# A mixture, scan, attention and expert block: the first group's sum over states is split between GpSimd and TensorE, and the instruction list is replaced

## What was changed

For the groups in `half_y`, which is group 0 alone, the second half of the state sum (columns 512 to 1023 of a `chain` slot) no longer goes through GpSimd. TensorE multiplies it with the 128 x 128 identity, in float32, and lets the 16 products add up in `ffn_sum`. GpSimd adds the first half alone. At the end VectorE adds `ffn_sum` to the second half of `y_sum` (which holds the skip term) ahead of the product with the gate. TensorE issues the product of state s right behind the `c` product of state s + 1, and that of state 15 in `att.end`. A `chain` slot is now free when GpSimd's and TensorE's part are both done, and the first expert sum waits for VectorE's reading of the bank. In the list, `mix.m0/0` and `mix.m1/0` (gate chunks) now stand ahead of `mix.cwA/0` (the transposes of the routing weights), and the rest of the list is another order of the same items, in all groups.

```diff
-    set.mix mix.xT/0 mix.lgA/0 mix.router/0 mix.cwA/0 mix.m0/0 mix.w0/0 mix.m1/0 mix.m2/0 mix.m3/0 mix.w1/0 mix.w2/0
+    set.mix mix.xT/0 mix.lgA/0 mix.router/0 mix.m0/0 mix.m1/0 mix.cwA/0 mix.m2/0 mix.w0/0 mix.m3/0 mix.w1/0 mix.w2/0
...
-    scan.c15/0 scan.a15/0 scan.h15/0 scan.r15/0 mix.w2/2 pre.sp/1 pre.du/1 att.end/0 scan.b0/1 mix.m3/2 scan.skip/1
-    scan.c0/1 mix.w3/2 scan.b1/1 scan.a0/1 att.op/0 att.norm/0 scan.h0/1 scan.r0/1 mix.m4/2 att.xn2T/0 att.q0/0
...
+    scan.r15/0 pre.sp/1 att.end/0 scan.rows/1 pre.du/1 scan.b0/1 mix.w1/2 scan.a0/1 mix.m3/2 att.op/0 scan.c0/1
+    mix.w2/2 att.norm/0 scan.skip/1 mix.w3/2 scan.b1/1 scan.h0/1 att.mask/0 scan.r0/1 mix.m4/2 att.xn2T/0 att.q0/0
...
+        half_y = [0]
+        pe_y = Steps(sem("pe_y"), [(g, f"y{s}") for g in half_y for s in range(NS)])
+        dve_y = Steps(sem("dve_y"), [(g, "sum") for g in half_y])
...
+                    if k >= 3 and g in half_y:
+                        pool.wait_ge(*pe_y.at(f"y{k - 3}", g))
+                    elif k < 3 and g - 1 in half_y:
+                        pool.wait_ge(*pe_y.at(f"y{NS - 3 + k}", g - 1))
...
-                    pool.tensor_tensor(y_sum[:], y_sum[:], chain_slot(s, g),
+                    n = T if g in half_y else 2 * T
+                    pool.tensor_tensor(y_sum[:, 0:n], y_sum[:, 0:n], chain_slot(s, g)[:, 0:n],
                                        ALU.add).then_inc(*pool_scan.done(f"y{s}", g))
...
+                    if g in half_y:
+                        dve.wait_ge(*pe_y.at(f"y{NS - 1}", g))
+                        dve.tensor_tensor(y_sum[:, T:], ffn_sum[:], y_sum[:, T:], ALU.add).then_inc(*dve_y.done("sum", g))
+                        dve.wait_ge(*dve_y.at("sum", g))
                     dve.tensor_tensor(res, res, y_sum[:], ALU.mult).then_inc(*dve_att.done("yg", g))
...
+                    if s and g in half_y:
+                        add_y(s - 1, g)
+
+            def add_y(s, g):
+                pe.wait_ge(*dve_scan.at(f"read{s}", g))
+                pe.matmul(ffn_sum[:], ident[:], chain_slot(s, g)[:, T:], start=(s == 0), stop=(s == NS - 1),
+                          skip_group_check=True).then_inc(*pe_y.done(f"y{s}", g))
+
             def att(item, g, claim):
-                if item == "op":
+                if item == "end":
+                    if g in half_y:
+                        add_y(NS - 1, g)
+                elif item == "op":
...
                     else:
                         pe.wait_ge(*dve_set.at("eb"))
+                        pe.wait_ge(*dve_y.at("sum", 0))
```

More of the change, by code:

```diff
@@ L86 @@
[L86 to L95, removed]
@@ L96 @@
[L96 to L129, removed]
-    scan.h1/4 att.V3/2 mix.m3/5 att.W3/2 att.xn2T/3 ffn.norm/2 scan.c1/4 scan.r1/4 scan.a2/4 mix.m4/5 mix.xT/6
@@ L141 @@
-    pre.sp/5 scan.r12/4 scan.a13/4 scan.b15/4 scan.h13/4 ffn.e13/2 mix.m0/6 scan.a14/4 scan.c13/4 scan.r13/4 att.W1/3
-    scan.h14/4 att.V2/3 scan.rows/5 mix.m1/6 scan.c14/4 scan.a15/4 scan.r14/4 mix.m2/6 att.T3/3 scan.h15/4 mix.cwA/6
-    scan.c15/4 scan.r15/4 ffn.e14/2 mix.w0/6 mix.w1/6 pre.r0/5 ffn.acc14/2 pre.du/5 att.end/4 ffn.fin/2 mix.m3/6
-    mix.w2/6 scan.b0/5 att.mask/4 scan.a0/5 scan.b1/5 scan.h0/5 att.W2/3 att.op/4 att.V3/3 scan.c0/5 att.norm/4
-    mix.w3/6 scan.skip/5 scan.b2/5 att.W3/3 att.xn2T/4 ffn.norm/3 scan.r0/5 mix.m4/6 scan.a1/5 att.q0/4 scan.h1/5
@@ L156 @@
-    scan.h12/5 scan.r12/5 scan.b14/5 pre.su0/6 ffn.e13/3 pre.su1/6 scan.a13/5 pre.bc/6 scan.h13/5 att.V1/4 scan.c13/5
-    pre.d/6 att.N3/4 ffn.e14/3 pre.sp/6 scan.b15/5 att.W1/4 scan.a14/5 scan.r13/5 att.T2/4 scan.rows/6 scan.h14/5
-    scan.c14/5 scan.a15/5 scan.r14/5 ffn.acc14/3 scan.h15/5 att.V2/4 scan.c15/5 scan.r15/5 mix.m2/7 mix.w1/7 att.T3/4
-    ffn.fin/3 scan.skip/6 att.W2/4 att.end/5 pre.du/6 att.op/5 scan.b0/6 mix.w2/7 att.mask/5 att.V3/4 scan.c0/6
-    att.norm/5 scan.a0/6 att.W3/4 att.xn2T/5 ffn.norm/4 pre.r0/6 scan.h0/6 scan.b1/6 scan.r0/6 scan.b2/6 pre.r1/6
@@ L171 @@
-    scan.b14/6 pre.su1/7 ffn.e11/4 scan.a13/6 scan.r12/6 ffn.e12/4 scan.h13/6 pre.bc/7 scan.b15/6 scan.a14/6
-    scan.c13/6 att.W1/5 att.T2/5 scan.r13/6 scan.h14/6 scan.a15/6 scan.c14/6 att.V2/5 scan.r14/6 pre.d/7 scan.c15/6
-    scan.h15/6 ffn.e13/4 scan.r15/6 ffn.e14/4 pre.sp/7 att.T3/5 pre.du/7 scan.a0/7 scan.rows/7 scan.skip/7 att.end/6
-    ffn.acc14/4 scan.b0/7 ffn.fin/4 scan.h0/7 att.W2/5 att.op/6 scan.a1/7 att.V3/5 att.norm/6 scan.c0/7 scan.b1/7
-    scan.b2/7 scan.r0/7 att.W3/5 scan.b3/7 att.xn2T/6 scan.c1/7 scan.h1/7 att.q0/6 att.q1/6 ffn.norm/5 scan.r1/7
@@ L186 @@
-    att.V2/6 scan.h14/7 scan.c14/7 scan.r14/7 scan.a15/7 scan.h15/7 att.W2/6 att.T3/6 scan.c15/7 att.V3/6 ffn.acc14/5
-    scan.r15/7 ffn.fin/5 att.end/7 att.W3/6 ffn.norm/6 att.op/7 ffn.xfT/6 att.mask/7 att.norm/7 ffn.lgD/6 ffn.z15/6
-    att.xn2T/7 att.q0/7 ffn.router/6 att.q1/7 att.q2/7 att.q3/7 att.q4/7 att.q5/7 att.q6/7 att.q7/7 att.k/7 att.v/7
-    att.S0/7 ffn.cwD/6 att.S1/7 ffn.acc-1/6 att.P0/7 ffn.e0/6 ffn.e1/6 att.N0/7 ffn.e2/6 ffn.e3/6 ffn.e4/6 att.P1/7
-    att.T0/7 att.N1/7 att.S2/7 ffn.e5/6 att.V0/7 att.T1/7 att.W0/7 att.S3/7 ffn.e6/6 att.P2/7 att.V1/7 ffn.e7/6
@@ new lines @@
+    mix.w3/0 mix.m4/0 mix.moe/0 mix.xy/0 set.scan mix.norm/0 mix.xT/1 mix.xnT/0 mix.lgA/1 pre.u0/0 pre.su0/0 pre.u1/0
+    pre.su1/0 mix.router/1 pre.bc/0 pre.d/0 pre.sp/0 pre.du/0 mix.cwA/1 mix.m0/1 scan.rows/0 scan.b0/0 mix.w0/1
+    mix.m1/1 scan.a0/0 scan.b1/0 mix.w1/1 scan.skip/0 scan.h0/0 scan.a1/0 scan.c0/0 scan.r0/0 pre.r0/0 scan.b2/0
+    scan.h1/0 mix.m2/1 scan.c1/0 scan.r1/0 mix.m3/1 scan.c2/0 scan.b3/0 scan.a2/0 scan.h2/0 mix.w2/1 scan.b4/0
+    scan.r2/0 scan.b5/0 scan.a3/0 mix.m4/1 mix.w3/1 pre.r1/0 scan.c3/0 scan.h3/0 scan.r3/0 scan.a4/0 scan.h4/0
@@ new lines @@
+    mix.moe/1 scan.c4/0 scan.a5/0 mix.xy/1 scan.b6/0 scan.r4/0 mix.norm/1 mix.xT/2 scan.h5/0 mix.lgA/2 set.last
+    mix.router/2 scan.c5/0 scan.r5/0 scan.a6/0 scan.h6/0 mix.xnT/1 scan.b7/0 scan.b8/0 pre.u0/1 scan.c6/0 scan.r6/0
+    scan.a7/0 scan.c7/0 scan.h7/0 scan.b9/0 pre.u1/1 pre.su0/1 scan.r7/0 scan.a8/0 scan.h8/0 scan.c8/0 scan.b10/0
+    scan.a9/0 scan.r8/0 scan.h9/0 mix.cwA/2 scan.a10/0 pre.r0/1 scan.c9/0 scan.b11/0 scan.r9/0 pre.su1/1 scan.b12/0
+    scan.h10/0 scan.c10/0 scan.r10/0 mix.m0/2 scan.a11/0 mix.w0/2 scan.c11/0 scan.h11/0 scan.a12/0 scan.r11/0 pre.r1/1
@@ new lines @@
+    scan.b13/0 scan.h12/0 pre.bc/1 scan.c12/0 scan.r12/0 mix.m1/2 scan.b14/0 scan.b15/0 scan.a13/0 pre.d/1 scan.c13/0
+    scan.h13/0 scan.r13/0 scan.a14/0 scan.c14/0 scan.h14/0 scan.a15/0 scan.h15/0 scan.r14/0 mix.m2/2 scan.c15/0
+    scan.r15/0 pre.sp/1 att.end/0 scan.rows/1 pre.du/1 scan.b0/1 mix.w1/2 scan.a0/1 mix.m3/2 att.op/0 scan.c0/1
+    mix.w2/2 att.norm/0 scan.skip/1 mix.w3/2 scan.b1/1 scan.h0/1 att.mask/0 scan.r0/1 mix.m4/2 att.xn2T/0 att.q0/0
+    att.q1/0 scan.c1/1 scan.a1/1 att.q2/0 mix.xT/3 att.q3/0 scan.h1/1 scan.a2/1 scan.b2/1 scan.b3/1 att.q4/0 scan.r1/1
@@ new lines @@
+    att.q5/0 scan.h2/1 scan.b4/1 scan.a3/1 att.q6/0 scan.c2/1 att.q7/0 att.k/0 scan.h3/1 scan.r2/1 att.v/0 scan.b5/1
+    att.S0/0 scan.c3/1 scan.r3/1 scan.a4/1 scan.b6/1 att.P0/0 scan.h4/1 scan.c4/1 scan.r4/1 att.S1/0 scan.a5/1
+    att.N0/0 scan.b7/1 scan.h5/1 mix.moe/2 scan.c5/1 scan.a6/1 scan.h6/1 att.T0/0 mix.xy/2 mix.norm/2 scan.r5/1
+    att.P1/0 scan.b8/1 att.S2/0 att.N1/0 mix.lgA/3 scan.c6/1 scan.r6/1 mix.xnT/2 scan.a7/1 att.V0/0 scan.h7/1
+    scan.b9/1 mix.m0/3 scan.a8/1 scan.c7/1 att.T1/0 scan.r7/1 scan.h8/1 att.S3/0 att.P2/0 mix.router/3 scan.b10/1
@@ new lines @@
+    scan.a9/1 att.N2/0 scan.c8/1 scan.r8/1 att.P3/0 scan.h9/1 scan.a10/1 scan.b11/1 att.W0/0 pre.u0/2 scan.c9/1
+    mix.cwA/3 scan.r9/1 scan.b12/1 scan.c10/1 pre.u1/2 scan.h10/1 scan.a11/1 pre.su0/2 scan.r10/1 pre.su1/2 scan.c11/1
+    scan.h11/1 att.V1/0 scan.r11/1 mix.w0/3 scan.b13/1 mix.m1/3 mix.w1/3 scan.c12/1 scan.b14/1 scan.a12/1 scan.h12/1
+    pre.bc/2 scan.r12/1 scan.a13/1 mix.m2/3 scan.h13/1 att.W1/0 scan.b15/1 pre.d/2 scan.c13/1 scan.rows/2 scan.r13/1
+    pre.sp/2 mix.m3/3 scan.a14/1 att.N3/0 scan.c14/1 scan.h14/1 att.T2/0 scan.r14/1 scan.a15/1 scan.h15/1 pre.r0/2
@@ new lines @@
+    mix.m4/3 scan.c15/1 pre.r1/2 att.V2/0 att.T3/0 scan.a0/2 scan.r15/1 att.end/1 pre.du/2 att.W2/0 mix.w2/3 mix.w3/3
+    att.op/1 att.V3/0 scan.c0/2 att.norm/1 scan.b0/2 att.W3/0 att.xn2T/1 ffn.norm/0 mix.xT/4 att.q0/1 scan.h0/2
+    att.q1/1 ffn.xfT/0 scan.b1/2 ffn.lgD/0 scan.skip/2 ffn.router/0 scan.r0/2 att.q2/1 scan.a1/2 att.q3/1 scan.b2/2
+    att.q4/1 att.q5/1 scan.c1/2 scan.h1/2 scan.b3/2 att.mask/1 scan.a2/2 scan.r1/2 ffn.z15/0 mix.lgA/4 ffn.cwD/0
+    att.q6/1 att.q7/1 scan.c2/2 att.k/1 scan.h2/2 scan.r2/2 att.v/1 scan.b4/2 att.S0/1 scan.a3/2 ffn.acc-1/0 att.S1/1
@@ new lines @@
+    att.P0/1 scan.b5/2 scan.h3/2 scan.c3/2 att.N0/1 mix.moe/3 ffn.e0/0 scan.r3/2 scan.a4/2 att.P1/1 mix.xy/3 ffn.e1/0
+    scan.h4/2 ffn.e2/0 scan.c4/2 scan.r4/2 ffn.e3/0 scan.a5/2 mix.norm/3 att.N1/1 att.T0/1 scan.c5/2 scan.h5/2
```

(48 more changed lines are left out.)

90 lines of the change are left out of this document (43 added, 47 removed).

## What the kernel has to compute

```python
# x = x + scan_block(mixture(x));  x = x + experts(attention(x))
# mixture: 8 small gated experts, 2 chosen for each token, and a shared one
# the scan block (x2n: normalised mixture output, through a short convolution)
def step(h, inp):                       # over the 128 tokens of a sequence
    d_t, B_t, C_t, u_t = inp            # h: (batch, 256 channels, 16 states)
    dA = jnp.exp(d_t[..., None] * A)
    dBu = d_t[..., None] * B_t[:, None, :] * u_t[..., None]
    h = dA * h + dBu
    y = jnp.einsum('bds,bs->bd', h, C_t)     # the sum over the 16 states
    return (h, y)
...
y = ys + u * D
y = y * jax.nn.silu(res)
out = y @ out_proj_w.T;  return x + out
# attention: 16 heads of 64, one shared key and value head, softmax, layer norm
# experts: 15 experts of 128 -> 128 -> 128, 3 chosen for each token, and a shared one
```

## Baseline

| | before |
|---|---|
| median of 3 runs | 1080.2 us (1079.79 to 1080.53) |
| profiled execution: its time | 1082.18 us |
| profiled execution: its span | 1080.3 us |
| TensorE (PE) busy | 943.2 us, 87% |
| VectorE (DVE) busy | 884.0 us, 82% |
| GpSimd (POOL) busy | 732.6 us, 68% |
| ScalarE (ACT) busy | 729.2 us, 68% |
| mean granted TensorE clock | 0.946 of full |

### Its profile

How to read it: one execution, slowest core, us unless ns; L and a number is a source line. 1 busy time by engine, 2 the same in 40 slices (tenths; PEclk the granted TensorE clock), 3 DMA queues, 4 the chain that set the end, 5 groups by cost and what they waited for, 6 DMA issues and landing times. The chain is left out here.

```text
span 1080.3 us, 17818 instructions
## 1 busy us (share of the span) xinstructions
PE 943.2 (87%) x5420; PEld 598.6 (55%) x5420; DVE 884.0 (82%) x2442; ACT 729.2 (68%) x1977; POOL 732.6 (68%) x318
## 2 busy tenths in 40 slices
...
DMA packets 63863, 77.34 MB, mean 72 GB/s; under 512 B 13303, under 2 KB 31648, under 8 KB 63768
## 3 DMA queue, kind: packets, MB, share of 16 engines
...
## 5 line engine op out<-in xcount | busy, mean ns | idle before, releaser
L681 POOL TENSOR_TENSOR y_sum<-y_sum,chain 128x1024 f32<-128x1024 f32 x128 | 302.7, 2364 | 116.2 <-DVE chain L1158 102.8
L671 POOL TENSOR_TENSOR chain<-du,b_wide 128x1024 f32<-128x1024 f32 x128 | 304.7, 2389 | 45.6 <-DVE du L1140 37.7
L1152 DVE TENSOR_TENSOR_SCAN chain<-decay,chain 128x512 f32<-128x512 f32 x256 | 297.5, 1204 | 14.7 <-POOL chain L671 9.0
L905 ACT ACTIVATE sc<-sc,neg_max 128x129 f32<-128x129 f32 x512 | 197.8, 392 | 15.7 <-DVE neg_max L1189 15.7
L851 ACT ACTIVATE decay<-delta,a_neg 128x508 f32<-128x508 f32 x256 | 168.9, 682 | 54.4 <-DVE chain L1152 52.6
L687 POOL TENSOR_TENSOR sc<-sc,den 128x2048 f32<-128x2048 f32 x32 | 115.5, 3610 | 85.5 <-DVE den L1196 85.5
L1466 PEld LDWEIGHTS ffn_sum<-f_w,fh 128*128 128x128 f32 x960 | 125.8, 194 | 76.2 <-issue 38.3
L1158 DVE TENSOR_TENSOR chain<-chain,c_wide 128x1024 f32<-128x1024 f32 x128 | 154.9, 1211 | 3.9 <-PE c_wide L1387 1.9
L1189 DVE CUSTOM_DVE_ANT_0 sc<-work,bias,s_null 128x128 f32<-128x128 f32 x512 | 141.2, 346 | 15.3 <-PE work L1432 15.1
L1466 PE MATMUL ffn_sum<-f_w,fh 128*128 128x128 f32 x960 | 131.6, 281 | 10.5 <-DVE fh L1218 10.4
L1301 PE MATMUL work<-xf_t,f_w 128*128 128x512 f32 x240 | 128.1, 618 | 3.1 <-DVE neg_max L1189 2.9
...
## 6 DMA issues: line engine op xcount, KB each, us to landing
b_wide<-b_dram SPq DMA_DIRECT2D x128, 256.0 KB, 3.2
cw_wide<-cw_dram SPq DMA_DIRECT2D x120, 256.0 KB, 3.4
...
```

Of the source, the lines that this page charges most:

```text
L671: pool.tensor_tensor(slot.rearrange("p (h t) -> p h t", h=2), du[:], b_wide[:, k % 4, :].unsqueeze(1).to_broadcast([P, 2, T]), ALU.mult).t ...
L681: pool.tensor_tensor(y_sum[:], y_sum[:], chain_slot(s, g), ALU.add).then_inc(*pool_scan.done(f"y{s}", g))
L905: ins = act.activation(sc[:, s, h, :], sc[:, s, h, :], ACT.Exp, bias=neg_max[:, s, h:h + 1], scale=-1.0, accum_out=den[:, s, h:h + 1])
L1152: dve.tensor_tensor_scan(half, decay[h][:], half, 0.0, ALU.mult, ALU.add).then_inc(*dve_scan.done(f"state{s}_{h}", g))
```

## Measured

Run time went down by 1.3%.

| | before | after |
|---|---|---|
| median | 1079.99 us (1078.97 to 1080.53, 4 runs) | 1065.91 us (1065.4 to 1066.8, 4 runs) |
| ratio, 95% interval | | 0.9871 (0.986 to 0.9883) |
| profiled execution: time, span | 1082.18, 1080.3 us | 1066.8, 1065.0 us |
| mean granted TensorE clock | 0.946 | 0.963 |

What follows compares the result with a forecast made beforehand. It took VectorE and GpSimd to limit the first group's scan. 5.5 us there and 1 us from gate chunks gave 1080.2 - 6.5 = 1073.7 us; it predicted 1073.5 us, between 1064 and 1082 us.

Steps and rivals of the forecast that it cites:

- TensorE has room, and its 16 products, 14 us in all, are off the path: First group's scan: 16 float32 products, some 0.87 us each, fit in TensorE's 31 us of idle time between 80 and 160 us.
- The 0.87 us of the sum: First group's scan: the forecast's time for each float32 product of 128x512 on TensorE, 14 us for 16.
- Half of each addition, 19 us in all, leaves GpSimd: First group's scan: half of each 2.352 us addition, about 1.18 us for each of 16 states, is taken from GpSimd.
- The scan of the first group gains 5.5 us, of 8 at most, since a shorter addition lets VectorE set the pace: First group's scan: it could end about 8 us earlier at best; two thirds of that, 5.5 us, was forecast.
- The bound: First group's scan: at most about 8 us earlier, from VectorE's 8.8 us of idle time between 80 and 160 us.
- The 18.9 us that GpSimd waits for VectorE: First group's scan: GpSimd already waits 18.9 us for VectorE's products, so the 19 us would not come back whole.
- A microsecond from gate chunks no longer standing behind routing: First group: a gain of 1 us because gate chunks no longer stand behind routing.
- A worse order of all later groups could cost 8 us, so about 1084 us: Where TensorE and VectorE are both at 94%: one per cent worse interleaving loses the early gain; chance of slower 0.20.
- 6.5 us of gain: Whole kernel: the forecast gain, 5.5 us from the first group's scan and a microsecond from gate chunks.
- an early start is carried whole to the end: After the first group: TensorE is busy 131.25 of 140 us with unchanged work, so the 6.5 us reach the end.

## Review

### Why the prediction was right in its direction and half the size

**The main cause.** The kernel gains 14.1 us mainly because attention of the first group, which later fills TensorE, begins 13.3 us earlier: the product with the gate starts at 145.0 in place of 158.3 us, and from there to the last group's gate product both kernels need the same 790 us. The new order of the list brings VectorE's steps of the first scan forward, and the half sum (half of each addition of that scan moved from GpSimd to TensorE) keeps GpSimd from taking that back. With the new order the first recurrence starts 6.4 us earlier, and by state 9 of the 16 VectorE is 10.7 us ahead, 2.9 us of them a wait for the attention mask that is gone. The last 2.4 us come behind the last state, where `du`, a product of VectorE for the second group that took 2.79 us, stood ahead of the gate product and now stands behind it. With the new list but the whole sum on GpSimd, 8.6 us at the gate product are lost again, and the kernel gains 4.1 us (ratio 0.9962, 0.9943 to 0.9981) in place of 13.9 (0.9871, 0.986 to 0.9883). Of these 8.6 us, 5.8 are lost by state 5, most of them at four normalising instructions of VectorE, which took 6.80 us beside three instructions of GpSimd that ran back to back, in place of 2.11 us beside the shorter sum. Behind that VectorE waits for GpSimd's drives (3.3 us) and for its last sum (2.0 us).

**"TensorE has room, and its 16 products, 14 us in all, are off the path": right, with the price too low.** The 0.87 us of the sum was the price of one instruction, and a float32 product is two: 32 instructions, 19.1 us. With the products kept but GpSimd adding both halves as before, the kernel took 1076.92 us, as with the new list and no products (1075.86 us); the intervals, 0.9947 to 0.9991 and 0.9943 to 0.9981, overlap almost wholly.

**"Half of each addition, 19 us in all, leaves GpSimd": nearly right.** An addition took 1.27 in place of 2.35 us, 17.3 us for the 16; GpSimd's busy time as a whole fell from 732.6 to 713.5 us.

**"The scan of the first group gains 5.5 us, of 8 at most, since a shorter addition lets VectorE set the pace": near in number, by luck, and wrong in mechanism.** From the first recurrence to the gate product the scan went from 90.8 to 83.9 us, 6.9 us less, with the new addition of 0.69 us in it. But VectorE set the pace already. The bound took all of VectorE's 8.8 us of idle time for waits that a shorter addition gives back, and in the trace before only 1.2 us of waiting in that scan were for GpSimd's drives. The 18.9 us that GpSimd waits for VectorE were misread too: 6.8 of them belong to the second group's scan, and the other 12.1 all lie before 112 us. With the half sum alone, on the old list, VectorE's products with C of states 3 to 14 start within 0.3 us of where they were, and attention begins 0.5 us earlier. The half sum paid in the scan only where the list had let VectorE run ahead: with the new list the scan takes 92.4 us without it and 83.9 with it.

**"A microsecond from gate chunks no longer standing behind routing", and the rest of the list counted only as a risk: the step that failed.** The microsecond was the one term without a row behind it. The trace before had the number: TensorE waited 4.44 us for the routing weights ahead of these transposes, with gate chunks ready that need no routing. With this one item, the transposes, moved behind two pairs of gate chunks and nothing else changed, the kernel took 1076.66 us, ratio 0.9967 (0.9957 to 0.9977), 3.6 us in place of 1. The rest of the list had no gain in the sum at all. With the half sum there, the whole list is worth 7.3 us (6.6 us without it, 13.9 with it). With the half sum and the gate chunks on the old list the kernel took 1072.77 us (0.992, 0.9897 to 0.9944); with the new order up to state 8 of the first scan 1068.11 us (0.9886, 0.9864 to 0.9909); with the old order up to there and the new one behind it 1072.98 us (0.994, 0.9918 to 0.9962). The last two are clear of each other; the first two intervals overlap a little. So the measured times put the rest into the early order. In the single traces both parts bring attention forward, to 148.60 us with the new early order and 151.72 us with the new later one, from 158.23 us with neither.

**"A worse order of all later groups could cost 8 us, so about 1084 us": did not happen.** The later groups took the same time. (6.5 us of gain and 8 us of cost make 1081.7 us, not 1084.) That an early start is carried whole to the end was right.

What stays open: where the 6.6 us come from that the kernel gains with the half sum alone on the old list (1072.7 us; 0.9915 to 0.9963). Its trace, of the longest of four executions, does not show them in the scan. TensorE's mean granted clock is 0.962 to 0.965 there against 0.945 to 0.954 before, and within the kernels the executions at a higher clock are mostly the shorter ones, so the clock is a rival that no run excludes on the old list. With the new list it is not the cause alone: with the products on TensorE but GpSimd adding both halves, executions at 0.960 to 0.968 still took 1072.76 us or more, and the changed kernel, at 0.960 to 0.963, at most 1066.8. Open too are 1.6 us between the kernel with the new order up to state 8 and the changed one, less than their intervals; in the trace of the former the gate product took 2.87 in place of 1.22 us, while GpSimd's next drive ran beside it. And it is open which of the single moves in the early order count. Moving three items of VectorE from ahead of the first gate product to behind it, as the new list also has them, gave 1076.06 us on the old list where 1072.77 were had without, so by themselves it is not those.
